# Two factor pairs moved in among the last attention tiles

## What was changed

The first two pairs are split and multiplied among the last attention tiles. ScalarE splits pair 0 between its steps 62 and 63 and pair 1 between 63 and 64; VectorE splits pair 0 inside step 63, behind the mask of the scores, and pair 1 at its end; TensorE multiplies pair 0 between steps 63 and 64 and pair 1 between 64 and 65. Because these sums take banks 0 to 3, the projections of tiles 62 and 63 go to banks 4 and 6 and the attention output of tile 63 to bank 5. The projections of these two tiles wait until the last scores are masked. The statistics of the last tile now follow the split of pair 2 on VectorE instead of that of pair 1.

```diff
+        LAST = TILES - 1
+        def y_bank(n):
+            return {LAST - 1: bank[4], LAST: bank[6]}.get(n, b_y)[:, 0:DIM]
+        def o_bank(n):
+            return (bank[5] if n == LAST else b_o)[:, 0:DIM]
...
 # ScalarE (move_o and move_y read o_bank(n) and y_bank(n))
-            tile_steps(step)
+            tile_steps(step, last=LAST - 1)
             act.wait_ge(factor_w_ready, 1)
-            for s in range(SLOTS):
+            split_factors(0, 0, 0)
+            step(LAST)
+            split_factors(0, 0, 1)
+            tile_steps(step, first=LAST + 1)
...
+            for s in range(2, SLOTS):
                 split_factors(0, 0, s)
 # VectorE, in step(t)
                 if has(t, -1):
                     mask_scores(t - 1)
+                if t == LAST:
+                    split_factors(0, 0, 0)
...
                 if has(t, -3):
                     layer_norm1(t - 3)
+                if t == LAST:
+                    split_factors(0, 0, 1)
...
-            for s in range(SLOTS):
+            for s in range(2, SLOTS):
                 split_factors(0, 0, s)
-                if s == SPLITS - 1:
+                if s == 2:
                     layer_norm1(TILES - 1)
 # TensorE (products go to y_bank(t) and o_bank(t - 1)), in step(t)
                 if has(t, -2):
+                    if t > LAST:
+                        pe.wait_ge(scores_masked, TILES)
                     output_projection(t - 2)
...
-            tile_steps(step, first=-2)
+            tile_steps(step, first=-2, last=LAST)
+            pe.wait_ge(qk_used, TILES)
+            pe.wait_ge(y_used, LAST - 1)
+            pe.wait_ge(o_used, LAST)
+            add_pair(0, 0, 0, True)
+            step(LAST + 1)
+            add_pair(0, 0, 1, False)
+            step(LAST + 2)
...
-            pe.wait_ge(qk_used, TILES)
-            pe.wait_ge(o_used, TILES)
-            for s in range(SLOTS):
-                if s == 0:
-                    pe.wait_ge(y_used, TILES)
-                add_pair(0, 0, s, s == 0)
+            for s in range(2, SLOTS):
+                add_pair(0, 0, s, False)
```

More of the change, by code:

```diff
@@ L442, in move_o @@
                     act.wait_ge(y_ready, n)
-                o = b_o[:, 0:DIM].rearrange("p (k n) -> p k n", k=KT)
+                o = o_bank(n).rearrange("p (k n) -> p k n", k=KT)
                 copy(oT_high, o, ACT.Copy).then_inc(o_high, 1)
@@ L452, in move_y @@
                     act.wait_ge(y_added, n)
-                copy(y_sb[:], b_y[:, 0:DIM], ACT.Copy).then_inc(y_used, 1)
+                copy(y_sb[:], y_bank(n), ACT.Copy).then_inc(y_used, 1)
             def move_q(n):
@@ L520, in split_factors, with move_x1T @@
                     copy(factor_hl[:, 0, s % SPLITS, part], slot[:, s, part], ACT.Copy).then_inc(factor_high, 1)
+            tile_steps(step, last=LAST - 1)
             act.wait_ge(factor_w_ready, 1)
-            for s in range(SLOTS):
+            split_factors(0, 0, 0)
+            step(LAST)
+            split_factors(0, 0, 1)
+            tile_steps(step, first=LAST + 1)
+            def move_x1T(g, first_bank):
+                for k in range(KT):
+                    act.wait_ge(x1T_psum, 2 * g + k + 1)
+                    copy(x1T_hl[:, 0, k, :], bank[first_bank + k], ACT.Copy).then_inc(x1T_high, 1)
+            for s in range(2, SLOTS):
                 split_factors(0, 0, s)
@@ L690, in normalise_q, with split_factors @@
                                                op0=ALU.min, op1=ALU.mult).then_inc(qnorm_ready, 1)
+            def split_factors(fc, n, s):
+                pair = fc * PAIRS + n * SLOTS + s
+                high, low = factor_hl[:, 0, s % SPLITS], factor_hl[:, 1, s % SPLITS]
+                dve.wait_ge(s_slot[s], 32 * (fc * ROUNDS + n + 1))
+                dve.wait_ge(factor_high, 3 * pair + 1)
+                nc.vector.scalar_tensor_tensor(out=low[:, 0:DIM], in0=slot[:, s, 0:DIM],
+                                               scalar=factor_w[:, fc, bass.ds(n * SLOTS + s, 1)],
+                                               in1=high[:, 0:DIM].bitcast(F32), op0=ALU.mult, op1=ALU.subtract)
+                for i, part in enumerate(LARGE_HALVES):
+                    dve.wait_ge(factor_high, 3 * pair + 2 + i)
+                    last = nc.vector.tensor_tensor(low[:, part], slot[:, s, part], high[:, part].bitcast(F32), ALU.subtract)
+                last.then_inc(factor_low, 1)
             def step(t):
@@ L729, in _ @@
             tile_steps(step, first=-2)
[L732 to L744, removed]
             def normalise1(g):
@@ L871, in output_projection @@
                 for k in range(KT):
-                    last = split_product(b_y[:, 0:DIM], (oT_high[:, k, :], oT_low[:, k, :]),
+                    last = split_product(y_bank(t), (oT_high[:, k, :], oT_low[:, k, :]),
                                          (wout_hl[:, 0, k, :], wout_hl[:, 1, k, :]), first=(k == 0), last=(k == KT - 1))
@@ L918, in scores, with from_state @@
                 last.then_inc(scores_ready, 1)
-            def from_state(parity, first):
+            def from_state(o, parity, first):
                 halves = (1,) if first else (0, 1)
@@ L927, in from_state, with from_scores @@
                             column = k * P + half * HALF
-                            mm(b_o[rows, column:column + HALF], state_sb[rows, parity, half, k, :],
+                            mm(o[rows, column:column + HALF], state_sb[rows, parity, half, k, :],
                                qT[rows, parity, k, half * HALF:(half + 1) * HALF], start=(half == halves[0] and k == 0),
                                stop=False, skip_group_check=True)
-            def from_scores():
+            def from_scores(o):
                 for half in range(2):
@@ L937, in from_scores @@
                             column = k * P + half * HALF
-                            last = mm(b_o[r * PAIR:(r + 1) * PAIR, column:column + HALF], v_pairs[:, half, 4 * k + r, :],
+                            last = mm(o[r * PAIR:(r + 1) * PAIR, column:column + HALF], v_pairs[:, half, 4 * k + r, :],
                                       scores_sb[:, r, 2 * k + half, :], start=False, stop=True, skip_group_check=True)
@@ L970, in step @@
                         pe.wait_ge(o_used, t - 1)
-                    from_state(1 - parity, t % TILES_PER_SEQ == 1)
+                    from_state(o_bank(t - 1), 1 - parity, t % TILES_PER_SEQ == 1)
                 if has(t, 0):
@@ L984, in step @@
                     pe.wait_ge(scores_masked, t)
-                    from_scores()
+                    from_scores(o_bank(t - 1))
                 if has(t, 0):
```

## What the kernel has to compute

```python
def _compose_weight(logits, A, B):            # 64 primitives, rank 64
    vals, idx = jax.lax.top_k(logits, TOP_K)  # TOP_K = 32
    w = jax.nn.softmax(vals / TEMPERATURE)
    return jnp.einsum('k,kir,kro->io', w, A[idx], B[idx])

# attention, token by token, per head:
#   kv += k v^T ; ks += k ; out = q kv / max(q ks, 1e-6) ; then out @ w_out
x = _layernorm(x + attention(x, w_qkv, w_out))
W1 = _compose_weight(fc1_logits, fc1_A, fc1_B)     # 256 x 1024
W2 = _compose_weight(fc2_logits, fc2_A, fc2_B)     # 1024 x 256
x = _layernorm(x + gelu(x @ W1) @ W2)
```

## Baseline

| what | value |
|---|---|
| time, median of 3 runs | 942.14 us (940.87 to 944.41) |
| the profiled execution: time, span | 942.7 us, 940.9 us |
| busy: TensorE products (PE) | 881.6 us, 94% |
| busy: VectorE (DVE) | 671.0 us, 71% |
| busy: ScalarE (ACT) | 557.1 us, 59% |
| busy: GpSimd (POOL) | 346.5 us, 37% |
| products of the pairs, line 1029 | x576, 94.6 us, idle before them 5.1 us |
| loads of factors | x64, 320.0 KB each, 4.4 us to landing |

### One profiled run, no edit

How to read it: one execution, slowest core, us unless ns; L and a number is a source line. 1 busy time by engine, 2 the same in 40 slices (tenths; PEclk the granted TensorE clock), 3 DMA queues, 4 the chain that set the end, 5 groups by cost and what they waited for, 6 DMA issues and landing times.

```text
span 940.9 us, 35190 instructions
## 1 busy us (share of the span) xinstructions
PE 881.6 (94%) x14264; PEld 758.7 (81%) x14264; DVE 671.0 (71%) x1505; ACT 557.1 (59%) x1294; POOL 346.5 (37%) x408
## 2 busy tenths in 40 slices
PE   3899999999998999999699999999999999999996
PEld 2688888888887888888577998888888888888885
DVE  5788888788887887878456657666666666666664
ACT  3678778787877787787456554444444444444441
POOL 3577777777777777766330000000000000000000
PEclk8899999999999999999899999999999999999999
DMA  5422222222222222221189841111111111111101
GB/s 164 114 68 58 66 60 66 60 64 62 64 67 59 59 66 58 66 54 26 41 208 222 226 123 46 45 45 45 45 45 45 45 45 45 45 45 45 45 25 44
DMA packets 45672, 66.27 MB, mean 70 GB/s; under 512 B 5732, under 2 KB 39140, under 8 KB 45540
## 3 DMA queue, kind: packets, MB, share of 16 engines
q1 hardware_dynamic: 45540, 64.36, 24.3%
HBM read 39.18 MB, written 8.39 MB: 51 GB/s over the span
## 4 chain that ended last, share of the span: by engine, by line
issue 61%; POOL 16%; ACT 15%; PE 4%; DMA 1%; DVE 1%; POOLq 0%; SPq 0%; ACTq 0%; DVEq 0%
POOL scratch L326 8%; POOL qT L346 5%; ACT v_pairs L417 4%; ACT scratch L432 4%; POOL w_hl L337 4%; ACT qT_heads L463 3%; ACT w_hl L398 2%; PE psum L839 2%; ACT qT_heads L462 1%; PE psum L916 1%; DMA slot<-w_qkv 1%; DMA xT_in<-xT 1%; PE psum L938 0%; PE psum L881 0%; PE psum L894 0%
## 5 line engine op out<-in xcount | busy, mean ns | idle before, releaser
L839 PE MATMUL psum<-wqkv_hl,w_hl 128*128 128x512 f32 (+1 forms) x1536 | 346.9, 374 | 12.5 <-DVE wqkv_hl L586 10.0
L839 PEld LDWEIGHTS psum<-wqkv_hl,w_hl 128*128 128x128 f32 x1536 | 263.1, 190 | 59.3 <-issue 12.3
L553 ACT ACTIVATE split_store<-psum 128x512 fp32r<-128x512 f32 x128 | 76.7, 600 | 203.3 <-PE psum L839 203.1
L1092 PE MATMUL psum<-w_hl,split_store 128*128 128x512 f32 x512 | 179.5, 396 | 0.0
L388 POOL TENSOR_TENSOR rstd<-var,exponent 128x4 f32<-128x4 f32 x16 | 16.1, 1007 | 440.7 <-DVE var L657 440.7
L1094 PE MATMUL psum<-w_hl,split_store 128*128 128x256 f32 x512 | 141.9, 277 | 0.0
L807 DVE TENSOR_TENSOR split_store<-scratch,split_store 128x512 fp32r<-128x512 f32 x128 | 88.6, 692 | 60.9 <-ACT scratch L557 60.8
L1092 PEld LDWEIGHTS psum<-w_hl,split_store 128*128 128x128 f32 x512 | 96.0, 188 | 21.6
L668 DVE TENSOR_TENSOR scores_sb<-psum,const_sb 128x1024 f32<-128x1024 f32 x64 | 78.4, 1225 | 30.0 <-PE psum L916 30.0
L1029 PE MATMUL psum<-split_store 128*128 128x256 f32 (+1 forms) x576 | 94.6, 326 | 5.1 <-DVE split_store L743 5.1
L1029 PEld LDWEIGHTS psum<-split_store 128*128 128x128 f32 x576 | 83.1, 193 | 16.4 <-DVE split_store L743 5.3
(11 more groups left out here) (97 smaller groups left out, 1478.1 us busy)
## 6 DMA issues: line engine op xcount, KB each, us to landing
slot<-factors SPq DMA_DIRECT2D x64, 320.0 KB, 4.4
xT_in<-xT SPq DMA_DIRECT2D x64, 128.0 KB, 3.2
stream<-x SPq DMA_DIRECT2D x64, 128.0 KB, 3.1
v_parts<-v_parts SPq DMA_DIRECT2D x128, 64.0 KB
scratch<-stream SPq DMA_DIRECT2D x16, 512.0 KB, 2.9
out<-stream SPq DMA_DIRECT2D x16, 512.0 KB, 2.9
slot<-w_qkv SPq DMA_DIRECT2D x2, 384.0 KB, 4.2
slot<-w_out SPq DMA_DIRECT2D x1, 256.0 KB, 5.0
```

The lines of the kernel that those rows point to most:

```text
L553: copy(hT_hl[:, 0, f, :], bank[f % RING], ACT.Gelu_apprx_tanh)
L839: product = mm(to, left[a], right[b], start=start and first and i == 0, stop=(last and i == 2) or not start, skip_group_check=not start)
L1092: mm(to.rearrange("p (a n) -> p a n", a=2), high, w2_hl[:, :, f, :], start=(f == 0), stop=True, skip_group_check=True)
```

## Forecast, written ahead of the run

It took TensorE as short of work, not of speed, around the last tiles. Pair 3 ending near 474.9 instead of 479.1 gains 4.2 us, taken as 4.5 with better-overlapping copies: 937.6 us, 8 times in 10 between 935.6 and 940.8.

## On the chip

Change in run time: -0.38%.

The changed kernel took 939.22 us (median of 20 runs, 935.67 to 942.79) against 942.49 us for the kernel before on the same chip. The ratio is 0.9962, with a 95% interval from 0.995 to 0.9974. By this ratio it is 3.6 us less (2.5 to 4.7); the two medians differ by 3.27 us. The profiled execution has a span of 937.7 us, 3.2 us under that of before.

The account below looks back on a forecast made before the run.

Parts of the forecast that it names:

- 2.49 us of idle ahead of the last projection: Last tiles on TensorE: pairs 0 and 1 fill 2.49 us of idle, add 5.54; last projection ends near 465.5 us.
- the wait behind the last projection: TensorE before pair 2: the wait of 2.95 us stays, pair 2's split following the projection's copy; pair 2 starts near 468.45.
- the clock's term of the sum: First four pairs on TensorE: 2.7 us lost to the clock, 13.76 where 11.08 would do; clock assumed to stay 1.00.
- a fallen clock: Remaining waits bring the clock down for two pairs; with colliding gathers, all gain and about 1 us more lost, 943 us.
- pair 3 wait 0.9 us for its split: Pair 3's split waits behind the statistics: starts 3.7 us after pair 2, 0.9 later than it could; ends near 474.9.
- copies of the projections that might overlap better: Projection copies may overlap a little better, taking the gain from 4.2 to 4.5 us.
- the gain reach the end: Stage behind: next gathers start earlier and TensorE is full (15.00 of 15 us), so the gain should reach the end.
- collide with the last tiles: Early gathers of 320 KB collide with the last tiles' transfers and code; with the remaining waits' clock drop, 943 us.

## Review

### Why the prediction was right in direction and near in size

The main cause of the gain is that pairs 0 and 1 took the place of waits of TensorE: its waits between the last score products and the fourth pair fell from 5.44 to 2.85 us. A smaller loss to the clock came with it. From the last transposition of queries to the first product of the feed-forward network the traces show 3.46 us less. With the waits filled by idle products in both kernels, so that the clock stayed at 1.00, the move alone was worth 1.87 us of these; the other 1.59 us is the clock. With one trace for each kernel, and some tenths between like traces, the order of these two shares is not shown. The kernel became 3.6 us faster (ratio 0.9962, 0.995 to 0.9974), where 4.5 us were forecast.

- The forecast had the two pairs fill 2.49 us of idle ahead of the last projection and delay nothing. That held: the projection was to end near 465.5 us and ended at 465.72, and neither pair had a wait in front of it.
- It had the wait behind the last projection (TensorE's last product of attention) stay at 2.95 us, because the next pair's split follows the copy of that projection on ScalarE. That held: 2.85 us, and pair 2, the first pair behind attention, began at 468.57 against 468.45 forecast.
- The kernel before lost 2.7 us to the clock: its first four pairs took 13.76 us, and at full clock 11.08. The forecast let the clock stay at 1.00, so that all of this would come back. This is the step that failed. Behind the remaining wait the clock stood at its lower level, 0.50 or 1.2 GHz, for 3.4 us, and pair 2 took 4.7 us in place of 2.8. With 11 idle products in that wait the clock stayed up, pair 2 took 3.02 us, and the way to the feed-forward network became 1.03 us shorter; idle products in the waits of the kernel before made it 2.62 us shorter. So the clock's term of the sum was 1.6 us and not 2.7. The forecast did name a fallen clock, but only as part of the way to a slower kernel. The Trainium skill, page "TensorE: Matmul & The Clock Gate", Part 1, says that the throttled state is the default and that activity releases it; by that rule a wait left in place keeps its risk, and the traces agree, with a granted clock of 0.50 behind the wait and 1.00 where it was filled.
- It had pair 3 wait 0.9 us for its split, which follows the last tile's statistics on VectorE. That wait did not appear (the split was ready at 472.0 us, pair 2 ended at 473.2), since the slow pair hid it. With the clock held up it did appear, at 0.47 us. Two errors partly cancelled, and that the number came so near is in part luck.
- It added 0.3 us for copies of the projections that might overlap better. The wait ahead of pair 2 became 0.10 us shorter; no run shows the rest.
- It had the gain reach the end, since TensorE is full behind. That held: from the fourth pair's end to the feed-forward network it is 83.46 us before and 83.40 after.
- It feared that the loads of factors, which start 10 us earlier, would collide with the last tiles. Held back to about their old lead they left the kernel at 0.9953 of before (0.9936 to 0.9969): they neither helped nor hurt by an amount that can be measured.

The wait that remained was the next thing to gain: with pair 2 split ahead of the copy of the last projection, and pair 3 ahead of the last tile's statistics, it was gone, the clock stayed at 1.00 over both pairs, and the kernel took 0.9913 of the time before (0.9892 to 0.9935).

### What to carry to other kernels

A wait of TensorE had two prices here, its own length and the slower clock behind it. Shortening the waits paid back only a part of the second (1.6 of 2.6 us); filling or removing the wait that was left brought more. Price the two apart: put products that nobody reads into the wait, and see what the time does when nothing else is changed. When work is moved into a gap, look at the gap that is left, for what follows it may pay for the clock. The Trainium skill, page "TensorE: Matmul & The Clock Gate", section "HAM oscillation — how this bites in real kernels", advises to order a loop so that TensorE stays warm; here, in the kernel before, 2.6 us came back on the trace without any reordering, by idle products alone (ratio 0.9965, 0.995 to 0.9981).

### What the runs showed of the hardware

Half speed did not last equally long behind the same wait: behind 2.85 us it was 3.4 us in the trace of the changed kernel and 6.8 us in that of the same kernel with the loads of factors held back, some 0.6 us of it still in the wait, and pair 2 took 4.7 and 5.6 us. Nor did the same wait always bring the clock down: the wait of 1.56 to 1.57 us in front of the last transposition of queries stands in all six traces, and only one of them, that of the kernel in which pair 2 was split ahead of the last copy, shows 0.50 behind it. So a term for the clock taken from a single trace is uncertain by about a microsecond in this kernel.
